# Cross-attention with 32 contraction rows for each head, scores by pairs of key tiles

### What does this kernel compute?

```python
x = xattn_layer0(x, ctx)                   # 16 heads of 64
x = x + attn(ln(x), ln(x), causal) @ sa_wo + sa_bo
# the part that changes:
q = rope((ln(x) @ ca_wq + ca_bq) * HD ** -0.5)      # 256 queries, 16 heads of 8
k = rope(ctx @ ca_wk + ca_bk)                       # 1601 keys
v = ctx @ ca_wv + ca_bv
p = softmax(q @ k.T)                                # per batch and head
x = x + (p @ v) @ ca_wo + ca_bo
x = x + mlp(ln(x))
```

### Which lines change?

Each of a group's four heads gets 32 rows of its own in keys and queries: one row for the maximum, three times 8 for the parts, and the rest zero. A product reads 32 rows of one head instead of 128 rows with masked queries, and the masks go. The maximum is written into the query source, and the queries are turned a second time (QS) with it. Scores come by pairs of key tiles (KP = 7) in two halves of two heads each, with one exponential of 1024 columns a half; the values of both tiles of a pair follow one another. Loads, key parts and value copies are made for two groups at a time. The loops are unrolled.

```diff
-        layer1_attention(nc, "ca", xs, (w1("ln2_g"), w1("ln2_b")), [w1("ca_wq")], [w1("ca_bq")], q_hi, q_lo, None, kv_dram,
-                         w1("ca_wo"), w1("ca_bo"), KT, LAST, False, consts, identf, identb, maskq, maskk)
+        cross_attention(nc, xs, (w1("ln2_g"), w1("ln2_b")), [w1("ca_wq")], [w1("ca_bq")], q_hi, q_lo, kv_dram,
+                        w1("ca_wo"), w1("ca_bo"), consts, identf)
...
+    ITEMS_AT = [(2, 2, 1)] * 6 + [(2, 0, 0)]
...
+        ksrc = sb("ksrc", [P, 2, KT, 2 * HG, 32])
+        qsrc = sb("qsrc", [P, 2, QT, H1, 32])
+        V = sb("V", [P, 2, KT, 2 * HG, 32])
+        KX = sb("KX", [P, G1, KT * P], F32R)
+        QM = sb("QM", [P, 2, LQ], F32R)
+        QS = sb("QS", [P, 2, LQ], F32R)
+        pT = sb("pT", [P, 2, 2, 1024])
...
+            def turn_keys(t, i):
...
+                for n, kt in enumerate(range(TG * i, min(TG * i + TG, KT))):
+                    wd = kw(kt)
+                    last = nc.tensor.transpose(pX[:, n * P:n * P + wd],
+                                               ksrc[0:wd, t // 2 % 2, kt, t % 2 * HG:t % 2 * HG + HG, :].rearrange("p j r -> p (j r)"),
+                                               identf[0:wd, 0:wd])
+                last.then_inc(x_mm, 1)
...
+            def max_items(t, items):
...
+                    if at >= 2:
+                        pe.wait_ge(m_red, at - 1)
+                    rows = slice(32 * j, 32 * j + 32)
+                    nc.tensor.matmul(mb[m % 2][:, 0:CH], QM[rows, t % 2, qt * P:(qt + 1) * P],
+                                     KX[rows, t % G1, CSTART[c]:CSTART[c] + CH], start=True, stop=True).then_inc(m_mm, 1)
...
+            def key_scores(t, kp, hp):
...
+                if at >= 2:
+                    pe.wait_ge(ex, at - 1)
+                for kk in range(2):
...
+                    for jj in range(2):
+                        rows = slice(64 * hp + 32 * jj, 64 * hp + 32 * jj + 32)
+                        last = nc.tensor.matmul(st[hp][0:wd, jj * 512 + kk * LQ:jj * 512 + (kk + 1) * LQ],
+                                                KX[rows, t % G1, kt * P:kt * P + wd], QS[rows, t % 2, :], start=True, stop=True)
+                last.then_inc(st_mm, 1)
...
+            def values(t, kp):
+                pe.wait_ge(ex, half(t, kp, 1) + 1)
...
+                for kk in range(2):
...
+                    for j in range(HG):
+                        at = j % 2 * 512 + kk * LQ
+                        last = nc.tensor.matmul(pO[32 * j:32 * j + 32, 0:LQ], V[0:wd, t // 2 % 2, kt, t % 2 * HG + j, :],
+                                                pT[0:wd, kp % 2 ^ t * KP % 2, j // 2, at:at + LQ], start=kt == 0, stop=kt == KT - 1)
+                last.then_inc(pv, 1)
...
+            for s in range(-3, TASKS):
...
+                for kp in range(KP):
+                    nt, nk = (s, kp + 1) if kp + 1 < KP else (s + 1, 0)
+                    max_items(s + 2, items_of(kp, 0))
+                    if kp == 1 and closes:
+                        turn_output(s - 1)
+                    if kp == 2 and closes:
+                        project_output(s - 1)
+                    if live:
+                        key_scores(nt, nk, 0)
+                    if kp == 0 and s >= 1:
+                        turn_values(s - 1)
+                    max_items(s + 2, items_of(kp, 1))
+                    if live:
+                        key_scores(nt, nk, 1)
+                        values(s, kp)
+                    max_items(s + 2, items_of(kp, 2))
+                    if kp == 0:
+                        turn_queries(s + 1, "S")
+                    if 1 <= kp <= 4:
+                        turn_keys(s + 3, kp - 1)
+                    if kp == 5:
+                        turn_queries(s + 3, "Q")
...
+            for s in range(-3, TASKS):
+                for kp in range(KP):
+                    probabilities(s, kp, 0)
+                    if kp == 0 and s >= 1:
+                        values_copy(s - 1)
+                    if kp == 1:
+                        queries_copy(s + 1, "S", QS)
+                    if 2 <= kp <= 5:
+                        keys_copy(s + 3, kp - 2)
+                    probabilities(s, kp, 1)
```

More of the change, by code:

```diff
@@ L1422, in _, with cross_attention, kw, items_of @@
             steps(dve, step)
+def cross_attention(nc, xs, norm, w, b, q_hi, q_lo, kv_dram, wo, bo, consts, identf):
+    name = "ca"
+    TASKS = B * G1
+    KP = (KT + 1) // 2
+    NI = QT * NCH * HG
+    def kw(kt):
+        return LAST if kt == KT - 1 else P
+    PX_ORDER = []
+    for s in range(-3, TASKS + 1):
+        closes = s >= 1 and (s - 1) % G1 == G1 - 1
+        if s >= 1:
+            PX_ORDER.append(("O", s - 1))
+        if 0 <= s + 1 < TASKS:
+            PX_ORDER.append(("S", s + 1))
+        if closes:
+            PX_ORDER.append(("A", s - 1))
+        if 0 <= s + 3 < TASKS:
+            PX_ORDER.append(("K0", s + 3))
+        if closes:
+            PX_ORDER.append(("P", s - 1))
+        if 0 <= s + 3 < TASKS:
+            PX_ORDER += [("K1", s + 3), ("K2", s + 3), ("K3", s + 3), ("Q", s + 3)]
+    PX_AT = {u: i for i, u in enumerate(PX_ORDER)}
+    BY_DVE = ("O", "P")
+    ITEMS_AT = [(2, 2, 1)] * 6 + [(2, 0, 0)]
+    def items_of(kp, place):
+        first = sum(sum(x) for x in ITEMS_AT[:kp]) + sum(ITEMS_AT[kp][:place])
+        return range(first, first + ITEMS_AT[kp][place])
+    with ExitStack() as ctx:
+        def sb(nm, shape, dt=F32):
+            return ctx.enter_context(nc.sbuf_tensor(f"{name}_{nm}", shape, dt))
+        def sem(nm):
+            return ctx.enter_context(nc.semaphore(f"{name}_{nm}"))
+        wo_sb, bo_sb = sb("wo", [P, D]), sb("bo", [P, D])
+        kvb = sb("kvb", [P, 2, KT, 2 * D])
+        ksrc = sb("ksrc", [P, 2, KT, 2 * HG, 32])
[5 more added lines that the diff above has]
+        pT = sb("pT", [P, 2, 2, 1024])
+        mxc = sb("mxc", [P, 2, QT, HG, NCH])
+        OT = sb("OT", [P, LQ])
+        rden = sb("rden", [P, 2, QT, HG])
+        A = sb("A", [P, QT, D])
+        AT = sb("AT", [P, LQ])
+        st = [ctx.enter_context(nc.psum_tensor(f"{name}_st{i}", [P, 1024], F32)) for i in range(2)]
+        mb = [ctx.enter_context(nc.psum_tensor(f"{name}_mb{i}", [P, 512], F32)) for i in range(2)]
+        pO = ctx.enter_context(nc.psum_tensor(f"{name}_pO", [P, 512], F32))
+        pX = ctx.enter_context(nc.psum_tensor(f"{name}_pX", [P, 512], F32))
+        (project_load, project_vector, _, project_scalar, project_turns, project_products), (
+            q_ready, _, projected) = normed_projection(
+                nc, ctx, name, xs, *norm, w, b, consts["rope"], identf, q_hi, q_lo, None,
+                [st[0][:, 0:512], st[0][:, 512:1024], st[1][:, 0:512], st[1][:, 512:1024]], [mb[0], mb[1], pO])
+        c_in, kv_free = sem("c_in"), sem("kv_free")
+        kv_in = [sem(f"kv_in{i}") for i in range(2)]
+        blank, k_hi, k_ready, q_split, v_ready = sem("blank"), sem("k_hi"), sem("keys_ready"), sem("q_split"), sem("v_ready")
+        x_mm, x_act, x_dve = sem("x_mm"), sem("x_act"), sem("x_dve")
+        m_mm, m_red, m_neg = sem("m_mm"), sem("m_red"), sem("m_neg")
+        st_mm, ex, pv, o_ev = sem("st_mm"), sem("ex"), sem("pv"), sem("o_ev")
+        biased, rd = sem("biased"), sem("rd")
+        block = ctx.enter_context(nc.Block())
+        def half(t, kp, hp):
+            return (t * KP + kp) * 2 + hp
+        @block.sync
+        def _(sp):
+            project_load(sp)
+            sp.dma_start(wo_sb[:], wo).then_inc(c_in, 16)
+            sp.dma_start(bo_sb[:], row_everywhere(bo)).then_inc(c_in, 16)
+            for bb in range(B):
+                if bb >= 2:
+                    sp.wait_ge(kv_free, bb - 1)
+                sp.dma_start(kvb[:, bb % 2].rearrange("p t n -> p (t n)"), kv_dram[bb]).then_inc(kv_in[bb % 2], 16)
+        @block.gpsimd
+        def _(pool):
+            nc.gpsimd.memset(ksrc[:, 0], 0.0).then_inc(blank, 1)
+            pool.wait_ge(blank, 1)
+            nc.gpsimd.memset(ksrc[:, 0, :, :, 0:1], 1.0).then_inc(blank, 1)
+            def keys(hb):
+                bb, hf, slot = hb // 2, hb % 2, hb % 2
+                k = kvb[:, bb % 2, :, hf * 64:(hf + 1) * 64].rearrange("p t (h e) -> p t h e", e=HD1)
+                pool.wait_ge(kv_in[bb % 2], 16 * (bb // 2 + 1))
+                if hb >= 2:
+                    pool.wait_ge(x_mm, PX_AT["K3", 2 * (hb - 2) + 1] + 1)
+                for lo in (1, 1 + HD1):
+                    last = nc.gpsimd.tensor_copy(ksrc[:, slot, :, :, lo:lo + HD1].bitcast(F32R), k)
+                last.then_inc(k_hi, 1)
+                pool.wait_ge(k_hi, hb + 1)
+                nc.gpsimd.tensor_tensor(ksrc[:, slot, :, :, 1 + 2 * HD1:1 + 3 * HD1], k,
+                                        ksrc[:, slot, :, :, 1:1 + HD1], ALU.subtract).then_inc(k_ready, 1)
+            def queries(bb):
+                pool.wait_ge(q_ready, 2 if bb == 0 else 4)
+                if bb >= 2:
```

(221 more changed lines are left out.)

### Where does the old version spend its time?

The page is one execution under the profiler, slowest core; times in us unless marked ns, Lnnn a source line. Parts: engine busy times, 40 slices in busy tenths (PEclk is TensorE's granted clock), DMA queues, the critical chain, the costliest instruction groups (busy, mean ns, idle before and its releaser), DMA issues. The chain is left out here.

```text
span 2971.3 us, 60230 instructions
## 1 busy us (share of the span) xinstructions
PE 2821.5 (95%) x20328; PEld 2090.1 (70%) x20328; DVE 2008.0 (68%) x4113; ACT 1687.3 (57%) x4020; POOL 329.2 (11%) x488
## 2 busy tenths in 40 slices
PE   7999999999999999999999994996999999999998
PEld 6888888888888887888888883664555555555554
DVE  5666665666665665666666667777887877788772
ACT  4555655565555555555555552664465656566565
POOL 1101002002002002002002004222111111011100
PEclk9999999999999999999999997998999999999999
DMA  2010000100100100100100000001000000000000
GB/s 73 10 33 6 28 15 5 39 4 5 39 4 5 39 4 7 39 4 6 39 4 8 27 0 15 1 0 34 24 24 2 23 24 1 24 24 23 2 1 23
DMA packets 34769, 51.03 MB, mean 17 GB/s; under 512 B 4200, under 2 KB 31216, under 8 KB 32624
## 3 DMA queue, kind: packets, MB, share of 16 engines
q1 hardware_dynamic: 34672, 49.61, 5.1%
HBM read 26.53 MB, written 14.68 MB: 14 GB/s over the span
## 5 line engine op out<-in xcount | busy, mean ns | idle before, releaser
L636 DVE TENSOR_REDUCE mx<-S 128x1 f32<-128x402 f32 x1024 | 572.5, 572 | 409.6 <-PE S L348 407.5
L532 ACT ACTIVATE prob<-S,negm 128x402 f32<-128x402 f32 (+1 forms) x1024 | 604.6, 594 | 249.2 <-DVE negm L639 247.8
L1375 DVE TENSOR_REDUCE ca_mxc<-ca_mb 128x1 f32<-128x402 f32 x960 | 539.4, 574 | 167.4 <-PE ca_mb L1161 137.7
L439 PE MATMUL tb<-identf,prob 128*128 128x128 f32 (+1 forms) x3328 | 503.4, 274 | 4.8 <-ACT prob L532 4.8
L439 PEld LDWEIGHTS tb<-identf,prob 128*128 128x128 f32 (+1 forms) x3328 | 407.7, 140 | 83.4 <-issue 24.2
L1335 ACT ACTIVATE ca_pT<-ca_st 128x1024 f32<-128x1024 f32 (+1 forms) x416 | 421.6, 1034 | 75.6 <-PE ca_st L1178 75.3
L346 PE MATMUL S<-cTh,qh 128*128 128x402 f32 x1024 | 427.9, 418 | 10.6 <-ACT prob L532 6.6
L540 ACT COPY pT<-tb 128x512 f32<-128x512 f32 (+1 forms) x512 | 215.5, 421 | 380.0 <-PE tb L439 380.0
L645 DVE COPY pT<-tb 128x512 f32<-128x512 f32 x512 | 349.1, 682 | 112.1 <-PE tb L439 112.1
L372 PE MATMUL pO<-pT,V 128*64 128x256 f32 (+1 forms) x3328 | 399.7, 385 | 0.0
L1161 PE MATMUL ca_mb<-ca_KX,ca_QX 128*128 128x402 f32 x960 | 377.5, 409 | 20.4 <-issue 17.8
(11 more groups left out here) (224 smaller groups left out, 3202.8 us busy)
## 6 DMA issues: line engine op xcount, KB each, us to landing
kv_scratch<-kv SPq DMA_DIRECT2D x8, 1664.0 KB, 6.7
ca_kvb<-kv_scratch SPq DMA_DIRECT2D x8, 1664.0 KB, 6.9
Mr<-M SPq DMA_DIRECT2D x64, 128.0 KB, 2.0
ctx_tok<-in_ctx SPq DMA_DIRECT2D x8, 768.0 KB
out<-xs SPq DMA_DIRECT2D x4, 256.0 KB, 2.3
wq_sb<-in_L_xattn_wq SPq DMA_DIRECT2D x1, 512.0 KB, 3.8
wk_sb<-in_L_xattn_wk SPq DMA_DIRECT2D x1, 512.0 KB, 4.6
wv_sb<-in_L_xattn_wv SPq DMA_DIRECT2D x1, 512.0 KB, 5.1
```

Source lines behind the costliest of these rows:

```text
L439: last = nc.tensor.transpose(tb[g % 2][0:w, i * P:(i + 1) * P], prob[:, k % 2, kt * P:kt * P + w], identf[:])
L532: nc.scalar.activation(prob[:, k % 2, c * CH:c * CH + CH - lo], S[:, c, lo:CH], ACT.Exp, bias=negm[:, k % 2:k % 2 + 1], accum_out=dens[:, ...
L636: nc.vector.reduce_max(mx4[:, k % 2, c:c + 1], S[:, c, 0:CH], AX.X).then_inc(mx_c, 1)
L1375: nc.vector.reduce_max(mxc[:, g % 2, qt, j, c:c + 1], bank[:, 0:CH], AX.X).then_inc(c_red, 1)
```

### What were the times without the change?

| | |
|---|---|
| time, median of 3 runs | 2965.01 us (2960.46 to 2970.01) |
| span of the profiled execution | 2971.3 us |
| busy, whole span | PE 95%, PEld 70%, DVE 68%, ACT 57%, POOL 11% |
| one steady task: from one ca_negm reduction (L1379, at 2500.89) to the next (2525.62) | 24.7 us |
| products of VectorE for masked queries, one of each a task: L1365, L1407 | 1217 ns, 680 ns |
| reciprocal L1413 (one a task), product L1416 (two), reduction L1379 (one) | 203 ns, 185 ns, 186 ns |

### What happened to the run time?

Change in run time: +12.4%.

The changed kernel took 3330.39 us (median; 3320.5 to 3344.35) against 2962.74 us of the kernel before. The ratio is 1.1239, with a 95% interval of 1.1197 to 1.128. The prediction had been 2,940 us, between 2,880 and 2,990.

A forecast was written before the change was run, and what follows sets the result against it. The prediction took TensorE's in-order queue, busy 98%, as the bound. Six pairs at 3.7 us and a last tile at about 1.7 gave 23.9 us a task instead of 24.7, about 24 us saved: 2,940 us, between 2,880 and 2,990.

The forecast's parts named there:

- The step of the prediction that failed: Cross-attention before the change: TensorE's in-order queue bounds it, busy 98% of a steady stretch at the full granted clock.
- The strongest way to a slower kernel: 32-row products don't overlap, each half's four loads paid on TensorE: pair 4.0 us, about 2,995 us; slower by over 0.3%: 0.22.
- A pair of key tiles at the full clock: Turn 0.66 us, copy about 0.6, second half's exponential 1.04, two values bursts 1.14, one maximum product about 0.28: 3.7 us.
- The gain that was forecast, 24 us: Cross-attention: a task takes 23.9 us instead of 24.7, saving about 24 us over some 30 steady tasks.
- The two products with which VectorE masked the queries: Removed from VectorE, 1.22 and 0.68 us a task, leaving it a floor of 19.3 us a task.
- VectorE starve behind the values: In each pair of key tiles VectorE does five maxima, 2.87 us, and starves for about 0.8 us.
- one smooth task of 24.7 us: The old kernel's cross-attention task, said to be the sum of its key tiles' times on TensorE.
- The 1.60 us read for one key tile: Old kernel, one values burst to the next: 0.57 us of values, then two maximum products and two score products.
- Overlap of 32-row products: Score and maximum products on neighbouring rows may overlap on TensorE; with VectorE fed, a task nears 21 us, the kernel 2,855.
- Half of a pair's scores: Score products of one half of a pair of key tiles on TensorE, put at 0.3 us.
- The filling of the pipeline: The filling and the emptying of the pipeline around the steady tasks were taken as unchanged.

### Why was the prediction wrong?

**The main cause: TensorE's clock was down to 1.2 GHz.** The changed cross-attention multiplies over 32 rows where the old one multiplied over 128, and with that the granted clock of the stage went from between 0.97 and 1.00 to between 0.50 and 0.63 (windows of 100 us, 2300 to 2800). Products, value products and turns (transposing of keys and queries) all stretched: sixteen value matmuls took 1.93 us at the half clock and 1.07 us in a stretch at the full one, a pair of key tiles 6.45 instead of 4.18 us, a task 36.7 us on average instead of 25.9 before. The 31 tasks between the first and the last maximum make 336 of the 349 us by which the profiled span grew. That it is these 32-row products, and not the new order of work, was shown from both sides. With 128 rows put back into the maximum and score products, and order, instructions and waits of TensorE as changed, the clock was full and the kernel took 3019.64 us instead of 3330.39. With 32 rows in the old kernel's products and its order kept, the clock was 0.50 and the kernel took 3356.51 us instead of 2968.25 (one run). When cross-attention began the clock was low in all of these kernels; with 128 rows in all these products it was full again from 2150 us on, with 32 rows in all of them it was not.

**The step of the prediction that failed** was its first: it noted that TensorE ran at the full granted clock before, and then summed the changed order from durations at that clock, for a kernel of 2,940 us. No term of the sum and no rival asked whether the clock stays when the matmuls change their shape. The strongest way to a slower kernel was given as 2,995 us, loads of weights that don't overlap, 30 us above the old time where 368 came.

**A pair of key tiles at the full clock** was put at 3.7 us, as a circle (a chain of waits that comes back to its start once a pair) through ScalarE: turn, copy, exponential, values, one maximum product. It measured 4.18 us in the changed kernel and 4.16 us with 128 rows. The circle that closes is one through VectorE. With 128 rows: the maximum product behind the values at 2601.02; VectorE starts at 2601.51 and must do three maxima, 1.7 us, before a bank is free for the last product of the pair at 2603.26; then scores, values from 2604.18, and the next such product at 2605.18. In the changed kernel's own stretch at the full clock the turn of the keys stands in the circle too: VectorE, done with the product behind the values, waits 0.39 us until 2594.07 for the next one, which comes after the turn begun at 2593.00; then two maxima, the last product at 2595.18, scores from 2595.26, values from 2595.80. The prediction saw VectorE starve behind the values, for about 0.8 us a pair; with 128 rows it was 1.32 us.

**The gain that was forecast, 24 us, was not there with the clock back either.** With 128 rows in all the products the kernel was 1.76% slower than before (1.46 to 2.06%), with 128 rows in the maximum products alone 1.0% slower in its one run. The two products with which VectorE masked the queries, 1.22 and 0.68 us a task, were gone as foreseen, but that circle, and not the sum of VectorE's work, sets the pace, so VectorE waited instead. Also, the saving had been counted from one smooth task of 24.7 us, to be cut to 23.9, and applied to all; the mean of the old kernel's tasks was 25.9 us, and the new order at the full clock, with 128 rows in the maximum products, took 26.1 us. (The 1.60 us read for one key tile do not give the 24.7 us by themselves: 13 of them make 20.8 us, and a tile with a turn took longer, 2.24 us from 2507.07 to 2509.31.)

**Overlap of 32-row products** was a hope left open in the prediction. 1536 score products were busy for 178.1 us over 32 rows, and for 247.0 us over 128, both in the new order at the full clock: 28% less, though a single one took longer, 332 instead of 287 ns. Half of a pair's scores, put at 0.3 us, took 0.54 us in the changed kernel at the full clock (2595.26 to the values at 2595.80).

```profile
L1639 PE MATMUL ca_st<-ca_QS,ca_KX 32*128 32x256 f32 x1536 | 178.1, 332 | 3.1 <-ACT ca_pT L1731 2.9
```

```profile
L1639 PE MATMUL ca_st<-ca_QS,ca_KX 128*128 128x256 f32 x1536 | 247.0, 287 | 1.8 <-ACT ca_pT L1731 1.7
```

(Groups by shape, 2100 to 2990; first with 128 rows in the maximum products alone, then in all.) The Trainium skill, page "TensorE: Matmul & The Clock Gate", section "Why this matters for your kernels", says that products on different strips of 32 rows run at the same time, with 3.07 times the speed for four strips and 512 columns. The traces here bear out an overlap, but of this smaller size, with two strips at a time and 256 columns.

**The filling of the pipeline** was assumed unchanged. From the last addition of self-attention to the first task's maxima it took 61.4 us instead of 47.4, a small part of the 349 us. Where the clock came back it is the larger part of what was lost: with 128 rows in the maximum products alone it took 58.3 us, 11 of the 23.9 us by which that run's span is longer than the old one, against 7.5 us in the 31 tasks. What makes it longer is open; the clock was lower there too, 0.57 from 2050 to 2100 against 0.75 in the old kernel.

### What carries over to other kernels?

Before matmuls are cut to fewer rows, look at the granted clock and ask whether it will hold: a stage that runs at the full clock can lose it when its products read fewer rows, and then every TensorE instruction of the stage pays, those that were not touched too. After such a change read the clock first, then the durations of an untouched group; if an untouched group stretched with the clock, as the value matmuls did here from 1.07 to 1.93 us, settle the clock before looking for new waits. Products over 128 rows with most of the queries' rows zero, as the old kernel had them, were not mere waste here: with them the clock was full.

### What was not expected of the hardware?

The clock did not follow from the time that TensorE counts as busy in the profile: it was 0.50 with TensorE busy for 100.00 of 100 us (old order, 32 rows), and 1.00 with 95.02 of 100 us (new order, 128 rows). The Trainium skill, page "TensorE: Matmul & The Clock Gate", section "The HAM clock gate (the "warmup" mystery)", says that the throttled state is the default, that activity releases it, and that there are two states, 1.2 and 2.4 GHz. The two levels are those seen here, 0.50 and 1.00.

Nor did it follow from the queries that weren't zero. A head's query has at most 25 rows that are not blank in both kernels, three times eight for the parts and one for the maximum: the old kernel reads them among 128 rows, the changed one among 32. The clock was full in the first and half in the second. But the other operand, the keys, changed along: of the rows of keys that a product reads, 128 are not blank in the old kernel and 25 in the changed one, and in each run here more rows came with more keys in them. Whether the clock goes by the rows that a product reads or by what stands in them is not shown.

The rows matter by kind of product: with 128 rows in the 32 maximum products of a task the stage's clock was 1.00, with 128 rows in the 52 score products it moved between 0.76 and 1.00 in windows of 100 us from 2200 to 3100. Why is open.
